# Layer 1's relu and sum as eight row-wise ScalarE activations with running sums, and one more split pair with its low part on VectorE

## The diff under test

Slot 1 of steps 2 to 14 goes from unsplit to split, with product in the PSUM buffer and low part on VectorE (the slots' letters go from "GNGGVGNGGN" to "GVGGVGNGGN"). Layer 1's relu of a step is taken by eight ScalarE activations of 128x64, one for each row, each adding its 64 values into one column of feat1 by the activation's running sum. Their element outputs go to two small buffers in turn. VectorE's sums of rel1 and their semaphore are gone, and what waited for them or for the relu waits for the activations' count.

```diff
--- before.py
+++ after.py
@@ -53,7 +53,7 @@
 
 
 WHO_FIRST = {-1: "NN", 0: "NNNVNNVNNV", 1: "NNNVNGGNGG", T - 1: "--GVGGVGGV"}
-WHO = "GNGGVGNGGN"
+WHO = "GVGGVGNGGN"
 
 
 
@@ -151,7 +151,7 @@
         z_lo = sb("z_lo", [P, NZ, 2, C], F32R)
         hid_r = sb("hid_r", [P, C], F32R)
         direct = sb("direct", [P, C])
-        rel1 = sb("rel1", [P, 2, C])
+        rel1 = sb("rel1", [P, 2, D])
         c0 = sb("c0", [P, sum(PACK0.values())])
         at0 = columns(PACK0)
         w0_parts = z[:, 0:2, :, :].rearrange("p n a c -> p (n a c)")[:, 0:sum(PACK_W0.values())]
@@ -224,7 +224,6 @@
         direct_moved = sem("direct_moved")
         ones_ready = sem("ones_ready")
         rel1_ready = sem("rel1_ready")
-        rel1_added = sem("rel1_added")
         top_mm = sem("top_mm")
         top_act = sem("top_act")
         y_ready = sem("y_ready")
@@ -387,10 +386,13 @@
 
             def relu_out1(t):
                 act.wait_ge(contracted, AT[t, NS - 1] + 1)
-                if t >= 2:
-                    act.wait_ge(rel1_added, t - 1)
-                nc.scalar.activation(rel1[:, t % 2, :], p_out1[:, t % 2, :], ACT.Relu,
-                                     bias=c0[:, at0["b1"]]).then_inc(rel1_ready, 1)
+
+                for b in range(RB):
+                    if t * RB + b >= 2:
+                        act.wait_ge(rel1_ready, t * RB + b - 1)
+                    nc.scalar.activation(rel1[:, b % 2, :], p_out1[:, t % 2, b * D:(b + 1) * D], ACT.Relu,
+                                         bias=c0[:, at0["b1"]],
+                                         accum_out=feat1[:, t, b:b + 1]).then_inc(rel1_ready, 1)
 
             def high_part(g):
                 if who(g) != "N":
@@ -506,10 +508,6 @@
                 dve.wait_ge(direct_ready, 2 * n + 2)
                 sum_over_d(feat0[:, n, :], direct[:, :], direct_added)
 
-            def add_rel1(t):
-                dve.wait_ge(rel1_ready, t + 1)
-                sum_over_d(feat1[:, t, :], rel1[:, t % 2, :], rel1_added)
-
             w1_low_part(0)
             multiply(0)
             multiply(1)
@@ -529,16 +527,11 @@
                             squares(t + 1)
                         if s == (9 if t == 0 else 7):
                             hidden_low(t + 1)
-                    if s == (3 if t == T - 1 else 1) and t >= 2:
-                        add_rel1(t - 2)
-                    if s == 9 and t == T - 1:
-                        add_rel1(t - 1)
                     if s == 2 and t % 2 == 1:
                         add_direct(t // 2)
             for g in range(len(SEQ) - LOW_LAG, len(SEQ)):
                 low_part(g)
             nc.vector.memset(ones[:, :], 1.0).then_inc(ones_ready, 1)
-            add_rel1(T - 1)
 
 
             dve.wait_ge(top_mm, H1 // P + 1)
@@ -569,7 +562,7 @@
                     pe.wait_ge(direct_ready, t + 1)
                     pe.wait_ge(hid_split, t + 1)
                 if s == NL0 and t >= 2:
-                    pe.wait_ge(rel1_ready, t - 1)
+                    pe.wait_ge(rel1_ready, RB * (t - 1))
                 if t == 0 and s in (S_A, S_B):
                     pe.wait_ge(w1_ready, 1 if s == S_A else 2)
                 buf = g % NZ
@@ -613,7 +606,7 @@
             pe.wait_ge(top_loaded, 16)
             pe.wait_ge(dense_loaded, 16)
             pe.wait_ge(direct_moved, 2)
-            pe.wait_ge(rel1_ready, T - 1)
+            pe.wait_ge(rel1_ready, RB * (T - 1))
             pe.wait_ge(ones_ready, 1)
             f_d = feat_d[:, :, :, :].rearrange("p n e b -> p (n e b)")
             f1 = feat1[:, :, :].rearrange("p t b -> p (t b)")
@@ -621,7 +614,7 @@
                 nc.tensor.matmul(h1_bank(k), wt1a[:, k * P:(k + 1) * P], f_d, start=True, stop=False)
 
             nc.tensor.matmul(h2_bank, ones[:, :], bt2, start=True, stop=False)
-            pe.wait_ge(rel1_added, T)
+            pe.wait_ge(rel1_ready, RB * T)
             for k in range(H1 // P):
                 nc.tensor.matmul(h1_bank(k), wt1b[:, k * P:(k + 1) * P], f1, start=False, stop=True).then_inc(top_mm, 1)
```

## What the kernel has to compute

```python
B, F, D = 1024, 32, 64                       # rows, fields, embedding size
e = stack([tbl_f[ids[:, f]] for f in range(32)], axis=1)      # (B, 32, 64)

def cin_layer(h, x0, W, b):                  # W: (128, H * 32)
    z = einsum('bhd,bmd->bhmd', h, x0).reshape(bsz, H * 32, d)
    return relu(einsum('bcd,oc->bod', z, W) + b[None, :, None])

out0 = cin_layer(e, e, W0, b0)
next_hidden, direct0 = out0[:, :64], out0[:, 64:]
direct1 = cin_layer(next_hidden, e, W1, b1)
z = sum(concatenate([direct0, direct1], axis=1), axis=-1)     # over d
h = maximum(concatenate([z, dense_ctx], 1) @ W_top1 + b_top1, 0)
h = maximum(h @ W_top2 + b_top2, 0)
y = h @ W_top3
```

## Baseline

| what | us |
|---|---|
| three runs, median (lowest to highest) | 307.64 (306.62 to 307.77) |
| the profiled execution | 307.16 |
| its span, slowest core (all cores 301.5 to 305.1) | 305.1 |
| TensorE busy | 262.6 (86%) |
| VectorE busy | 250.1 (82%) |
| GpSimd busy | 238.8 (78%) |
| ScalarE busy | 173.5 (57%) |
| six matmuls of one split pair, from start to start of the next pair, near 168 us | 1.40 |
| granted TensorE clock, slices 11 to 40 of 40 | 9 tenths or more |

### Its profile

How to read it: one execution, slowest core, us unless ns; L and a number is a source line. 1 busy time by engine, 2 the same in 40 slices (tenths; PEclk the granted TensorE clock), 3 DMA queues, 4 the chain that set the end, 5 groups by cost and what they waited for, 6 DMA issues and landing times.

```text
span 305.1 us, 4021 instructions; the slowest of 8 cores (301.5 to 305.1 us)
## 1 busy us (share of the span) xinstructions
PE 262.6 (86%) x930; PEld 174.7 (57%) x930; DVE 250.1 (82%) x246; ACT 173.5 (57%) x215; POOL 238.8 (78%) x124
## 2 busy tenths in 40 slices
PE   0000657999899999999999999999999999999996
PEld 0000223556476767676766767676767676767774
DVE  1100569799999999999999999998999999998961
ACT  2001252325867676768585857685858585765632
POOL 3777780006999998989898989899898989897870
PEclk9999997999999999999999999999999999999999
DMA  5399996692859996949395958585767677610000
GB/s 99 65 255 286 324 253 207 184 269 93 249 191 248 285 274 245 293 170 304 149 272 190 229 232 262 200 262 199 220 243 208 252 197 255 232 45 0 2 0 0
DMA packets 15161, 60.57 MB, mean 199 GB/s; under 512 B 2577, under 2 KB 5794, under 8 KB 8994
## 3 DMA queue, kind: packets, MB, share of 16 engines
q1 hardware_dynamic: 14114, 59.27, 61.2%
q0 software_dynamic: 1024, 1.05, 2.3%
HBM read 58.73 MB, written 1.57 MB: 198 GB/s over the span
## 4 chain that ended last, share of the span: by engine, by line
PE 79%; issue 12%; DVE 3%; ACT 2%; POOL 1%; DMA 1%; DVEq 0%; SPq 0%; ACTq 0%; POOLq 0%
PE p_out L594 75%; PE hid_ps L563 2%; POOL z_lo L344 1%; DMA c<-pack 1%; PE p_out L554 1%; DVE z L488 1%; PE u_ps L630 1%; ACT L350 0%; DVE pair L488 0%; DVE z_lo L494 0%; ACT z_hi L398 0%; DVE feat L503 0%; DVE w_lo L455 0%; ACT rel L392 0%; DVE w_t L453 0%
## 5 line engine op out<-in xcount | busy, mean ns | idle before, releaser
L344 POOL TENSOR_TENSOR z_lo<-z,z_hi 128x1024 fp32r<-128x1024 f32 x87 | 206.6, 2403 | 42.6 <-ACT z_hi L398 41.8
L488 DVE TENSOR_TENSOR z<-x_f,hid_ps 128x1024 f32<-128x1024 f32 x108 | 129.5, 1217 | 7.8 <-PE p_out L594 4.5
L594 PE MATMUL p_out<-z,w_t 128*128 128x512 f32 x212 | 102.5, 612 | 34.1 <-issue 34.1
L398 ACT CAST z_hi<-z 128x1024 fp32r<-128x1024 f32 x87 | 91.2, 1049 | 45.2 <-DVE z L488 44.5
L594 PE MATMUL p_out<-z_hi,w_hi 128*128 128x512 f32 x214 | 96.2, 450 | 0.3 <-issue 0.3
L594 PE MATMUL p_out<-z_hi,w_lo 128*128 128x512 f32 x214 | 84.5, 395 | 0.0
L594 PEld LDWEIGHTS p_out<-z,w_t 128*128 128x128 f32 x212 | 41.5, 196 | 69.4 <-issue 65.3
L594 PE MATMUL p_out<-z_lo,w_hi 128*128 128x512 f32 x214 | 68.0, 399 | 3.5 <-issue 2.3
L594 PEld LDWEIGHTS p_out<-z_hi,w_hi 128*128 128x128 f32 x214 | 40.3, 188 | 19.1 <-issue 11.6
L594 PEld LDWEIGHTS p_out<-z_hi,w_lo 128*128 128x128 f32 x214 | 40.3, 188 | 15.2 <-issue 6.9
L594 PEld LDWEIGHTS p_out<-z_lo,w_hi 128*128 128x128 f32 x214 | 40.0, 189 | 14.7 <-issue 5.5
(11 more groups left out here) (43 smaller groups left out, 107.0 us busy)
## 6 DMA issues: line engine op xcount, KB each, us to landing
x_f<-x_rows SPq DMA_DIRECT2D x32, 1024.0 KB
x_v<-x_rows SPq DMA_DIRECT2D x15, 1024.0 KB
x_u<-x_rows SPq DMA_DIRECT2D x16, 256.0 KB
top<-pack_top SPq DMA_DIRECT2D x1, 1346.0 KB, 17.4
x_rows<-emb SPq DMA_DIRECT2D x16, 64.0 KB
x_v<-x_rows SPq DMA_DIRECT2D x2, 512.0 KB
w_t<-w SPq DMA_DIRECT2D x2, 512.0 KB
z<-pack_w SPq DMA_DIRECT2D x1, 512.0 KB, 5.2
```

The source lines that it names most:

```text
L344: pool.tensor_tensor(z_lo[:, buf, :, :], z[:, buf, :, :], z_hi[:, buf, :, :], ALU.subtract).then_inc(zl_pool, 1)
L398: nc.scalar.copy(z_hi[:, g % NZ, :, :], product_of(g)).then_inc(zh_ready, 1)
L488: nc.vector.tensor_tensor(dst, rows, other.unsqueeze(1).to_broadcast([P, 2 * n, C]), ALU.mult).then_inc(z_ready, 1)
L594: last = nc.tensor.matmul(dst, w, x, start=(first and i == 0), stop=(ends and i == len(work) - 1))
```

## On the chip

The kernel now needs 3.1% more time.

The kernel with the change took 317.0 us, the kernel before 307.13 us (medians of four runs each). One of the four with the change took 336.58 us with the first die at a granted clock of 0.83; the ratio leaves it out, and the median of the other three (315.35, 316.66 and 317.33 us) is 316.66 us. The ratio is 1.0308, with a 95% interval from 1.0247 to 1.0369: slower by 3.1%, some 9.5 us.

What follows compares the result with a forecast made beforehand. The prediction took a full VectorE, waiting for ScalarE's cast of slot 1, to set a step of 16.4 us. It summed 307.6 + 10 (steps) - 2.5 (buffer lead) + 1 (tail) to about 316 us, range 305.5 to 324.

Steps and rivals of the forecast that it cites:

- VectorE is nearly full before: Middle steps: VectorE, full to about 0.6 us a step, loses a 0.68 us sum, gains a 1.22 us subtraction: plus 0.54.
- Narrow relus of 0.3 to 0.4 us each: ScalarE, layer 1: eight narrow relus with sums read out replace one of 0.69 us, taking 2.4 to 3.2 us.
- VectorE waits 0.5 to 1.3 us a step for slot 1's cast: VectorE's new subtraction after multiply 3 waits 0.5 to 1.3 us a step for ScalarE's cast behind the relus.
- The burst's excess: ScalarE, ahead of the casts of slots 0 and 1: eight narrow relus take 1.8 to 2.6 us more than now.
- The slack of 1.3 us: Slot 1's cast would end near 157.3 and multiply 3 near 158.7, leaving 1.3 us, less than the added ScalarE time.
- A step of 16.4 us: Middle steps: 15.5 us plus about 0.9 of waiting gives 16.4, 0.8 over today, 10 us in 13 steps.
- The lead of six buffers: The lead of six buffers absorbs some 2.5 us of the steps' added time first.
- The end grows by about 1 us: Tail of the kernel: the last eight narrow relus replace relu and sum, adding about 1 us.
- TensorE gains 0.3 to 0.45 us a step: TensorE, 13 steps: an unsplit pair of up to 1.88 us becomes a split one of 1.40, gaining some 0.3 to 0.45.
- The way to the other side: Narrow relus overlap at about 0.2 us each, VectorE sets 15.5 us a step, kernel 306 us; faster by over 0.5%: 0.21.

## Looking back

### Why the prediction was mostly right

The forecast was 316 us and the kernel took 317.0. **The main cause, shown:** layer 1's relu became a burst of eight narrow activations with running sums on ScalarE, 2.32 us where one had held it for 0.59. The burst stands directly ahead of ScalarE's casts for slots 0 and 1 of the next step (a slot is one pair of product tiles), and slot 1 is the new split pair, whose subtraction on VectorE needs that cast. VectorE, which had next to no time left, idled 0.78 us a step before that subtraction. With the same eight activations taken in pairs behind other casts and nothing else altered, the wait vanished, VectorE's step fell from 16.23 to 15.37 us and the kernel took 304.26 us, some 12 us less and 0.8% under the kernel before.

- *VectorE is nearly full before, and trades a 0.68 us sum for a 1.22 us subtraction, which leaves about 15.5 us a step without the new wait.* Right. VectorE was busy 180.5 of 186.6 us in twelve steps, and with the burst spread its step was 15.37 us.
- *Narrow relus of 0.3 to 0.4 us each, a burst of 2.4 to 3.2 us.* A little high: one starts every 0.29 us, 2.32 us for eight. Each is two instructions, 0.32 us and 0.21 us long, which overlap. The Trainium skill, "ScalarE: Activation LUTs", section "What ACT_TABLE_LOAD costs", has an ACTIVATE with a bias by pointer at about 280 ns plus 0.833 ns for each element, which gives an estimate of 333 ns for 64 of them; the trace agrees with 322 ns, and the one wide relu before has 688 ns for 512 where that rule gives an estimate of 707. So most of a narrow activation is a fixed cost (448 elements fewer save 366 of 688 ns), and the row-wise form pays it eight times.
- *VectorE waits 0.5 to 1.3 us a step for slot 1's cast, 0.9 in the middle.* Right in kind and place, and close in size by two errors that nearly cancel. The burst's excess is 1.73 us (2.32 less 0.59), under the 1.8 to 2.6 that were forecast. The slack of 1.3 us was read in a step in which VectorE also sums "direct", a reduction of 0.59 us from start to start; every second step lacks that sum and has as much less slack. The waits are 0.48 us and 1.08 us in turn.
- *A step of 16.4 us, 0.8 over before, 10 us in 13 steps.* The total is right, in part by luck: VectorE lost 0.68 us a step in twelve steps, 8.1 us, and the first step with the change added 2.4, more than three times a later one, with a wait of 2.21 us at the first subtraction behind the burst.
- *The lead of six buffers absorbs about 2.5 us of it.* Oversized: about half. VectorE's lead over TensorE did shrink, and did hide a part of the first loss: behind the first changed step, in which VectorE lost 2.4 us, TensorE came 1.6 us later than before (93.25 against 91.68 us for the same matmul), 0.4 of them from ahead of that step. At the other end, from VectorE's last squares to the end of the last contraction, there were 29.1 us before and 27.8 after. So 1.3 us of VectorE's loss were absorbed, and not 2.5.
- *The end grows by about 1 us.* Right: from the end of the last contraction to the end of the profiled span 7.7 us became 8.7, and the way from the last relu to the matmul that needs the sums grew from 1.63 to 2.62 us. With its measured terms the sum is 8.1 and 2.4 for the steps, less 1.3, plus 1.0, and 0.4 that stood ahead of the first changed step: the 10.6 us between the two profiled spans. By all runs the change costs some 9.5 us.
- *TensorE gains 0.3 to 0.45 us a step.* Right, but not to be seen in the kernel as changed, where TensorE waited 9.0 us for GpSimd's low parts in 195 us; before, it waited for none. With the burst spread it waits for nothing either, its step is 15.31 us against 15.62 before, and it holds 76% of the chain that ended last.
- *The way to the other side: the burst fits the slack, 306 us.* That is what spreading the burst did, at 304.26 us, and not through shorter relus (they have the same length) but through their place.

Each part alone costs less than the two together. With the row-wise relus alone, slot 1 unsplit, the kernel took 309.26 us, 2.2 us over before, and its steps in the loop were not longer (15.50 us by VectorE's squares against 15.55). With the split alone, wide relu and VectorE's sum kept, it took 311.32 us, and VectorE, full and without a wait, needed 15.96 us a step, 0.41 more. Together they cost 0.68 us a step, although the relus take VectorE's sum away.

### What to carry to other kernels

When work is moved to an engine with idle time, look at what stands behind it in that engine's order and who will wait for it; ScalarE was busy 57% of the time before and had room for all of the added work, but not for 2.3 us of it in one piece ahead of a hand-off. Compare the length of the added block with the slack of every hand-off across it, in every kind of step, and the second one too: with the split pair at slot 9, whose cast stands ahead of the burst, the wait for the cast was gone, but VectorE waited 0.52 us a step for the next result that ScalarE makes behind the burst, and the kernel took 312.84 us. Where such a block is divisible, spread it into the gaps ahead of which nobody waits; here that turned 3.1% slower into 0.8% faster.

### What the runs showed of the hardware that was not expected

Reading a running sum on ScalarE is an instruction of its own, 0.21 us long, of which only about 0.09 us show between starts (159.73 to 159.82). Within a burst in the loop the recorded lengths creep up, from 0.30 to 0.35 us for the activation and from 0.19 to 0.24 for the read, while starts stay 0.29 us apart, and the operations behind the burst are recorded longer too: squares of 668 ns where they were 631. With the activations in pairs they stay at 0.31 and 0.20. The starts don't move, so nothing here was slower for it; what the extra length is was not looked into.
